# Flamingo block: the first batch's normalised tokens stay on chip, with new orders around the first expert pair and attention's fill

## The edit

- The transposes of the first batch's two tiles are evicted straight into `z_raw0` and `z_raw1_first`; they are neither stored nor loaded. The sums and splits for its expert are placed earlier, in tiles 2 to 7.
- The second norm is (x - mean) * rstd in one operation; the two operations that made `shift` are gone. `y_lo_of` is four operations instead of one.
- In the first pair, forms 5 and 6 stand ahead of the last tile's transposes, and ScalarE's evictions of these behind its ReLUs. The next pair's weight parts stand ahead of the first pair's ReLU "22" for each batch, its W2 splits behind. The router of the last batch moves behind the second pair's form 4 and to PSUM bank 7.
- In the later batches, the splits of z stand behind W2 chunks 20, 21 and 23 to 27 (`Z_AFTER`) instead of 24 to 30, and the first pair's `wb` behind 28 instead of 30.
- At attention's fill, the last score tile of the first batch precedes the last query product; three quarters of that product follow it and the last quarter, its eviction and its store come in the first head. The packs of batches 2 and 3 wait each for the stores of its own slots.

```diff
@@ -253,7 +252,7 @@
         Y_BANK = 7
-        ROUTE_BANK = (7, 7, 7, 0)
+        ROUTE_BANK = (7, 7, 7, 7)
@@ -285,6 +284,8 @@
         PAIRS = B * NP
+        Z_AFTER = tuple(NF + i for i in (4, 5, 7, 8, 9, 10, 11))
@@ -364,11 +365,11 @@
                 load_v(0, 1)
-                for i in range(4):
-                    sp.wait_ge(qk_stored[i], 16 * 2 * NT)
-                sp.wait_ge(v_stored, 16 * B)
                 for b in (2, 3):
+                    for i in (2 * b - 4, 2 * b - 3):
+                        sp.wait_ge(qk_stored[i], 16 * 2 * NT)
                     load_pack(0, b)
+                    sp.wait_ge(v_stored, 16 * B)
@@ -472,8 +473,6 @@
                                      min_val=0, max_val=NE - 1)
-            load_z(0, 0)
-            load_z(0, 1)
@@ -584,27 +583,33 @@
                 pool.wait_ge(y_hi_ready, t)
-                pool.tensor_tensor(y_hl[:, u, 1, :, :], y[:, u, :, :], raw(y_hl[:, u, 0, :, :]), ALU.subtract
-                                   ).then_inc(y_lo_ready, 1)
+                for ct in range(CT):
+                    last = pool.tensor_tensor(y_hl[:, u, 1, ct, :], y[:, u, ct, :], raw(y_hl[:, u, 0, ct, :]), ALU.subtract)
+                last.then_inc(y_lo_ready, 1)
...
                 wait_count(pool, wa_lo_ready, 2 * g)
-                s1, s2, s3, s4 = (w_sum[:, i, :] for i in range(4))
+                s1, s2, s3 = (w_sum[:, i, :] for i in range(3))
...
                 pool.tensor_tensor(s2, s1, w_raw_of(g, 0, 0), ALU.subtract).then_inc(w_sum_ready, 1)
+            def last_weight_sum(g):
+                if g >= PAIRS:
+                    return
...
                 pool.wait_ge(w_sum_ready, 4 * g + 3)
-                pool.tensor_tensor(s4, w_raw_of(g, 0, 1), s2, ALU.subtract).then_inc(w_sum_ready, 1)
+                pool.tensor_tensor(w_sum[:, 3, :], w_raw_of(g, 0, 1), w_sum[:, 2 - 1, :], ALU.subtract
+                                   ).then_inc(w_sum_ready, 1)
...
                 for u in range(HB):
-                    pool.wait_ge(z_loaded[u], 16 * (b + 1))
+                    pool.wait_ge(z_loaded[u], 16 * b)
@@ -620,22 +625,21 @@
                 pool.wait_ge(rstd3_ready, t + 1)
-                pool.tensor_tensor(shift[:, :], moments[:, :, 0], rstd[:, :], ALU.mult).then_inc(shift_ready, 1)
-                pool.wait_ge(shift_ready, 2 * t + 1)
-                pool.tensor_scalar(shift[:, :], shift[:, :], -1.0, 0.0, ALU.mult, ALU.add).then_inc(shift_ready, 1)
...
                     pool.wait_ge(pT_ready, 2 * ALL)
-                pool.wait_ge(shift_ready, 2 * t + 2)
                 for j in range(TT):
-                    last = pool.tensor_scalar(z2[:, j, :], x1[:, u, j, :], rstd[:, j:j + 1], shift[:, j:j + 1],
-                                              ALU.mult, ALU.add)
+                    last = pool.tensor_scalar(z2[:, j, :], x1[:, u, j, :], moments[:, j, 0:1], rstd[:, j:j + 1],
+                                              ALU.subtract, ALU.mult)
...
                     weight_sums(0)
+                    last_weight_sum(0)
+                if t == NT - 2:
+                    weight_sums(1)
@@ -657,7 +661,9 @@
                 for p in range(NP):
-                    weight_sums(NP * b + p + 1)
+                    if b or p:
+                        weight_sums(NP * b + p + 1)
+                    last_weight_sum(NP * b + p + 1)
@@ -745,7 +751,7 @@
                     if is_last(b, B) and u == HB - 1:
-                        for ot in range(CT):
+                        for ot in range(CT - 1):
@@ -802,8 +808,14 @@
                     late_exponent(h, t - 3)
+                    if h == 0 and g == 1:
+                        exponent(0, NQ - 1)
+                        take_hi(NT - 1, OUTS - 1, 2 * CT - 1)
...
                     late_exponent(h, t - 2)
+                    if h == 0 and g == 1:
+                        store(q_scr, NT - 1, B - 1, HB - 1, CT - 1, 2 * CT - 1)
@@ -861,7 +873,9 @@
                 act.wait_ge(z2T_ready, CT * t + ct + 1)
-                act.activation(z2T[:, t % HB, ct, :], bank[:, z2T_bank(t, ct), :], ACT.Copy,
+                to = z_raw(0, t)[:, ct, :] if t < HB else z2T[:, t % HB, ct, :]
+                act.activation(to, bank[:, z2T_bank(t, ct), :], ACT.Copy,
@@ -876,9 +890,9 @@
             def z_hi_of(b, k):
-                if k == 0:
-                    act.wait_ge(z_loaded[0], 16 * (b + 1))
-                    act.wait_ge(z_loaded[1], 16 * (b + 1))
+                if k == 0 and b:
+                    act.wait_ge(z_loaded[0], 16 * b)
+                    act.wait_ge(z_loaded[1], 16 * b)
@@ -924,11 +938,12 @@
                     y_hi_of(t + 2)
-                wait_count(act, z_stored[t % HB], 16 * (t // HB))
+                wait_count(act, z_stored[t % HB], 16 * (t // HB - 1))
...
                     take_z2(t, ct)
-                store_z2(t)
-                for k in {NT - 5: (0, 3), NT - 4: (1, 2), NT - 3: (4, 5), NT - 2: (6,)}.get(t, ()):
+                if t >= HB:
+                    store_z2(t)
+                for k in {2: (0, 3), 3: (1, 2), 4: (4, 5), 5: (6,)}.get(t, ()):
@@ -974,11 +989,6 @@
                     keep_first(g)
-                    if g == 0:
-                        for ct in range(CT):
-                            take_z2(NT - 1, ct)
-                        store_z2(NT - 1)
@@ -988,26 +998,36 @@
                             act.wait_ge(x1_stored[u], 16 * B)
-                            act.wait_ge(z_stored[u], 16 * B)
+                            act.wait_ge(z_stored[u], 16 * (B - 1))
...
                         act.wait_ge(z2T_ready, CT * NT)
+                    if p == 0:
+                        wa_hi_of(g + 1)
                     h_hi(g, "22")
-                    wa_hi_of(g + 1)
-                    w2_hi_of(b, 2 * p)
-                    w2_hi_of(b, 2 * p + 1)
+                    if p:
+                        wa_hi_of(g + 1)
+                        w2_hi_of(b, 2 * p)
+                        w2_hi_of(b, 2 * p + 1)
...
                     h_hi(g, "21")
+                    if g == 0:
+                        for ct in range(CT):
+                            take_z2(NT - 1, ct)
+                        store_z2(NT - 1)
+                    if p == 0:
+                        w2_hi_of(b, 0)
+                        w2_hi_of(b, 1)
...
                     if b + 1 < B:
-                        i = m - (NF + 8)
-                        if 0 <= i < NPROD:
-                            z_hi_of(b + 1, ORDER[i])
-                        if i == NPROD - 1:
+                        if m in Z_AFTER:
+                            z_hi_of(b + 1, ORDER[Z_AFTER.index(m)])
+                        if m == NF + 12:
@@ -1106,9 +1126,10 @@
                             add_bias(0, j)
-                        for ot in range(CT):
+                        for ot in range(CT - 1):
...
                             add_bias(0, 4 + ot)
+                        add_bias(0, 3 + CT)
@@ -1146,6 +1167,9 @@
                             add_bias(h, j)
+                    if h == 0 and g == 1:
+                        take_lo(NT - 1, OUTS - 1, 2 * CT - 1)
@@ -1180,8 +1204,7 @@
                     dve.wait_ge(wp_lo_ready, CT)
-                    for u in range(HB):
-                        dve.wait_ge(z_loaded[u], 16)
+                    dve.wait_ge(z2T_taken, HB * CT)
@@ -1250,10 +1273,10 @@
                         dve.bn_stats(stats[:, j - 1, :], x1[:, u, j - 1, :]).then_inc(stats3_ready, 1)
-                    for i in {(NT - 4, 0): (1,), (NT - 4, 1): (3,), (NT - 3, 2): (2,), (NT - 2, 1): (4,)}.get((t, j), ()):
+                    for i in {(3, 1): (1,), (3, 2): (3,), (4, 2): (2,), (5, 2): (4,)}.get((t, j), ()):
                         first_z_sum(i)
-                    for k in {(NT - 3, 0): (0,), (NT - 3, 1): (3,), (NT - 2, 0): (1,), (NT - 2, 2): (2,),
-                              (NT - 1, 0): (4,), (NT - 1, 1): (5,)}.get((t, j), ()):
+                    for k in {(4, 0): (0,), (4, 1): (3,), (5, 1): (1,), (6, 0): (2,), (6, 1): (4,), (6, 2): (5,),
+                              (7, 0): (6,)}.get((t, j), ()):
@@ -1261,7 +1284,7 @@
                 if t:
-                    dve.wait_ge(shift_ready, 2 * t - 1)
+                    dve.wait_ge(z2_ready, t)
@@ -1330,25 +1353,29 @@
                     sum_u2(g)
-                    if g == 0:
-                        z_lo_of(0, 6)
                     sum_u3(g)
+                    if g == 1:
+                        add_route(B - 1)
                     sum_h(g, "22")
+                    if p == 0:
+                        wa_lo_of(g + 1)
...
                         wb_lo_of(g)
-                    if g == 0:
-                        add_route(B - 1)
-                    if g == 1:
-                        choose(B - 1)
-                    wa_lo_of(g + 1)
-                    w2_lo_of(b, 2 * p)
-                    w2_lo_of(b, 2 * p + 1)
+                        wa_lo_of(g + 1)
```

(60 more changed lines are left out.)

## What the kernel has to compute

```python
# x, ctx: (4, 1024, 512) f32; 16 heads of 32; 8 experts of 512 -> 2048 -> 512
q, kv = layernorm(x) @ W_q, ctx @ W_kv
attn = softmax((q @ k.T + position_bias) / SCALE)          # per head, bias 1024 x 1024
x = x + tanh(g_xattn) * ((attn @ v) @ W_proj)
z = layernorm(x)
scores = z.mean(axis=1) @ Wr + br                          # one expert per batch
e = argmax(scores, axis=-1)
x = x + tanh(g_ffn) * (relu(z @ W1[e] + b1[e]) @ W2[e] + b2[e])
```

## Baseline

| | |
|---|---|
| time, median of 3 | 2046.78 us (2046.49 to 2049.44) |
| the profiled execution: its time, its span | 2045.69 us, 2043.9 us |
| TensorE matmul (PE) busy | 2005.0 us, 98% of the span |
| TensorE weight load (PEld) busy | 1598.7 us, 78% |
| VectorE (DVE) busy | 1573.0 us, 77% |
| ScalarE (ACT) busy | 1271.7 us, 62% |
| GpSimd (POOL) busy | 1075.0 us, 53% |
| chain that ended last | PE 89%, DVE 5%, POOL 2%, DMA 2%, ACT 2%, issue 1% |
| granted clock, mean | 0.996 |

### Profiler output for the unedited kernel

The page is one execution under the profiler, slowest core; times in us unless marked ns, Lnnn a source line. Parts: engine busy times, 40 slices in busy tenths (PEclk is TensorE's granted clock), DMA queues, the critical chain, the costliest instruction groups (busy, mean ns, idle before and its releaser), DMA issues.

```text
span 2043.9 us, 37475 instructions
## 1 busy us (share of the span) xinstructions
PE 2005.0 (98%) x13956; PEld 1598.7 (78%) x13956; DVE 1573.0 (77%) x2496; ACT 1271.7 (62%) x2295; POOL 1075.0 (53%) x1034
## 2 busy tenths in 40 slices
PE   9999989999999999999999999889999999999999
PEld 8888877777777777777777777677887887887887
DVE  6444559999999999999999994566767767767773
ACT  3322259999999999999999994343443434443441
POOL 1121237878778787877878785662342324315221
PEclk9999999999999999999999999999999999999999
DMA  8665677655565665556566544962253253234223
GB/s 301 214 229 200 215 237 196 178 139 150 151 173 150 180 182 138 147 155 172 151 176 184 142 100 152 350 209 103 63 174 114 69 180 93 83 118 156 84 72 114
DMA packets 151460, 326.50 MB, mean 160 GB/s; under 512 B 15602, under 2 KB 48370, under 8 KB 149234
## 3 DMA queue, kind: packets, MB, share of 16 engines
q1 hardware_dynamic: 119666, 264.34, 44.6%
q10 hardware_dynamic: 31616, 59.77, 7.9%
HBM read 248.56 MB, written 75.50 MB: 159 GB/s over the span
## 4 chain that ended last, share of the span: by engine, by line
PE 89%; DVE 5%; POOL 2%; DMA 2%; ACT 2%; issue 1%; SPq 0%; DVEq 0%; ACTq 0%; POOLq 0%
PE bank L1483 22%; PE bank L1640 14%; PE bank L1665 12%; PE bank L1380 12%; PE bank L1395 12%; PE bank L1501 12%; PE bank L1560 3%; DVE zop L1174 2%; DVE w_lo L1219 1%; DMA z_raw_first<-z_scr 1%; PE bank L1437 1%; POOL z L632 1%; DMA w_raw<-W 1%; PE bank L1579 0%; DMA xin<-x 0%
## 5 line engine op out<-in xcount | busy, mean ns | idle before, releaser
L1069 DVE CUSTOM_DVE_ANT_0 xs<-bank,bias_sb 128x1024 f32<-128x1024 f32 x512 | 609.8, 1220 | 30.3 <-PE bank L1395 29.8
L707 ACT ACTIVATE xs<-xs,exp_bias 128x1024 f32<-128x1024 f32 x512 | 582.8, 1146 | 13.4 <-DVE exp_bias L1069 13.4
L573 POOL TENSOR_SCALAR xs<-xs,inv_sum 128x1024 f32<-128x1024 f32 x512 | 570.7, 1128 | 25.2
L1483 PEld LDWEIGHTS bank<-ident,xs 128*128 128x128 f32 x4096 | 468.8, 141 | 104.5 <-issue 44.3
L1483 PE MATMUL bank<-ident,xs 128*128 128x128 f32 x4096 | 537.4, 274 | 6.7 <-ACT probsT L671 4.5
L1130 DVE COPY probsT<-bank 128x512 f32<-128x512 f32 x512 | 334.5, 685 | 23.4 <-PE bank L1483 23.4
L1395 PE MATMUL bank<-pack 128*128 128x512 f32 x1024 | 347.6, 430 | 0.1
L671 ACT ACTIVATE probsT<-bank 128x512 f32<-128x512 f32 x512 | 290.5, 595 | 75.5 <-PE bank L1483 66.6
L569 POOL TENSOR_TENSOR inv_sum<-row_sum,minus_one 128x2 f32<-128x2 f32 x256 | 179.1, 700 | 220.8 <-ACT xs L707 220.8
L1501 PE MATMUL bank<-probsT,v_sb 128*32 128x256 f32 x4096 | 247.3, 382 | 0.0
L1501 PEld LDWEIGHTS bank<-probsT,v_sb 128*32 128x32 f32 x4096 | 120.1, 109 | 87.6 <-issue 21.3
(11 more groups left out here) (147 smaller groups left out, 3185.1 us busy)
## 6 DMA issues: line engine op xcount, KB each, us to landing
bias_sb<-bias SPq DMA_DIRECT2D x128, 512.0 KB, 5.6
pack<-q_scr SPq DMA_DIRECT2D x128, 256.0 KB, 5.9
pack<-k_scr SPq DMA_DIRECT2D x128, 256.0 KB, 6.6
w_raw<-W SPq DMA_DIRECT2D x128, 256.0 KB, 2.8
k_scr<-qk_out ACTq DMA_DIRECT2D x32, 512.0 KB, 3.7
q_scr<-qk_out ACTq DMA_DIRECT2D x32, 512.0 KB, 7.6
w_raw<-W1c SPq DMA_DIRECT2D x32, 512.0 KB, 3.7
xin<-x SPq DMA_DIRECT2D x8, 1024.0 KB, 7.6
```

The costliest lines, as they stand in the source:

```text
L573: pool.tensor_scalar(xs[:, k, :], xs[:, k, :], inv_sum[:, k:k + 1], 0.0, ALU.mult, ALU.add).then_inc(normalised, 1)
L707: act.activation(xs[:, i, :], xs[:, i, :], ACT.Exp, bias=exp_bias[:, i:i + 1], scale=-1.0, accum_out=row_sum[:, i:i + 1]).then_inc(exp_rea ...
L1069: dve.tensor_tensor_reduce(out=xs[:, j % NX, :], in0=scores_bank(j), in1=bias_sb[:, qt, :], scale=-INV_SCALE, scalar=3.4e38, op0=ALU.add, ...
L1483: last = pe.transpose(bank[:, pT_bank(h3, j, half), k * P:(k + 1) * P], xs[:, j % NX, kt * P:(kt + 1) * P], ident[:, :])
```

## Timing with the edit

The kernel now needs 1.3% more time.

| | before | after |
|---|---|---|
| time, median | 2047.41 us (2046.49 to 2049.44) | 2073.93 us (2072.94 to 2076.58) |
| ratio to before, 95% interval | | 1.0130 (1.0113 to 1.0148) |
| span of the profiled execution | 2043.9 us | 2070.9 us |
| granted clock, mean | 0.996 | 0.988 |
| GpSimd busy | 1075.0 us | 1111.3 us |

The kernel became 1.3% slower. The first view is the waits of TensorE over the span after the change (total, times, longest, in us), as in the earlier trace rows.

A forecast was written before the change was run, and what follows sets the result against it. TensorE, busy for 98% of the span, was taken as the bound, so only its waits could be won: 11.0 + 2.5 + 4 + 1 = 18.5 us, giving 2028.5 us, between 2021.5 and 2037.

The forecast's parts named there:

- 2.5 us of shorter waits: Second norm, other three waits: removing two shift operations and making residual y in four pieces wins 2.5 of 3.3 us.
- The hand-overs between the later batches: Three later batch boundaries, 2.6 us of waits: counted as zero, earlier weight parts against z's splits close to their loads.
- the way to a slower end: Later boundaries: z's splits stop W2 splits until the load lands, 9.2 us each, giving 2056 us; slower had chance 0.05.
- Attention's fill: Start of attention: TensorE waits 4.5 us; VectorE does the same work in another order, so 1 us was counted.
- the read-back of the first batch's z with its clock: Between projection and first expert pair: removing the load wins waits of 6.8 and 2.4 us plus 1.8 us of clock, 11.0.
- 4 in the first pair: First expert pair: waits for ReLU (2.8 us) and route (3.4 us) fall, less new waits; 4 of 6.2 us counted.

## Looking back

### Why the prediction was wrong

The forecast was 2028.5 us, faster by 18.5 us; measured were 2073.9 us, slower by 26.5 us. Two steps failed, and the first decides the sign.

**The norm's operation was taken to cost what the old one did.** The forecast saw that two small operations on `shift` fall away and credited them as part of 2.5 us of shorter waits; with them put back TensorE's waits behind the norm were 0.5 us in all, so they had at most that to win. It gave no price to the operation on the whole tile, which changed as well: from x * rstd + shift (multiply, add) to (x - mean) * rstd (subtract, multiply) on GpSimd. On 128x512 the first took 774 ns and the second 2079 ns, four times in each of eight tiles. With the norm put back and all else of the change kept, the kernel took 2038.7 us, 35.2 us less than the changed kernel and faster than before. With the new norm alone in the kernel before, it took 2078.1 us, 30.6 us more. This is the main cause of the slow-down: TensorE's wait behind the norm was 27.5 us after the change and 0.5 us with the norm put back. On top of these 27.0 us TensorE was busy 13.9 us longer for the same matmuls (2018.8 against 2004.9 us), with a granted clock of 0.82 in one stretch of 50 us; its other waits were 6.5 us shorter. The subtract itself makes the difference: in a run with other forms of the norm by tile, one operation took 772 ns with add and multiply, and with a subtract at the quickest 2072 ns (subtract, multiply) and 2081 ns (multiply, subtract), also where the mean lay in a tile of its own (2083 ns). The longer norm costs so much because it stands in a ring: the transposes wait for the norm, the next tile's last projection step stands behind the first two groups of them, and the next norm waits for that step's statistics. In the kernel before, the norm was ready ahead of TensorE in the undisturbed tiles; after the change TensorE waited for it in all eight, and one turn from norm to norm took 20.0 us, where a tile had taken 13.1 us.

**The hand-overs between the later batches were counted as zero.** The forecast weighed shorter weight waits against z's splits that come close to their loads and cancelled them. It named the right mechanism, that the splits of z four W2 chunks earlier stop the W2 splits until the load lands, but only as the way to a slower end, at 9.2 us for each hand-over. It happened, in part: ScalarE stood 3.8 us at the load in the first hand-over, TensorE waited 3.3, 3.7 and 4.1 us at the three, and its next matmuls took up to 0.63 instead of 0.39 us each. With the norm put back, moving only these splits and the `wb` behind them to their old places took 13.4 us off, from 2038.7 to 2025.3 us, so 4.5 us for each hand-over, half of what the slower end had assumed. VectorE's part in it is drawn out as well: its split of z took 2.43 us and that of W2 2.83 us there, 1.21 and 0.68 us at their quickest, while GpSimd made two sums of z (2.40 and 3.21 us). The Trainium skill's page SBUF — State Buffer, section "SBUF: two separate sides", says that an operation of VectorE with two SBUF inputs and one of GpSimd exclude each other on a shared port for the whole operation; these durations agree with it, and no run here tried it apart.

**The rest of the sum was near, in part by luck.** With both steps undone (the small operations on `shift` are then back too) the kernel took 2025.3 us, 22.1 us below before, where the forecast had 18.5 us. The terms missed in both directions. By stretches of that run against before:
- Attention's fill brought 4.0 us (the split of y began at 1247.9 instead of 1251.9 us). The forecast had 1 us: TensorE's wait there for ScalarE's copies fell from 4.5 to 0.2 us. Which of the edits at the fill did it was not tried apart.
- Projection and the first pair brought 13.6 us (123.3 instead of 136.9 us), where the forecast had 17.5 us: 11.0 for the read-back of the first batch's z with its clock, 2.5 for the norm's other waits and 4 in the first pair. The waits behind the read-back (6.8 and 2.4 us; the 6.8 us stood before the transposes of the fifth tile, which the forecast called the fourth), for the ReLU (2.8 us) and for the route (3.4 us) are gone, and the norm's other waits fell from 3.3 to 0.5 us. Against them stand two new ones. Making the residual of y in four pieces does let VectorE in between, as the forecast said (an operation of VectorE on 128x1024 of z took 4.8 us beside the whole and up to 2.3 us beside the pieces), but at a price that it left out: 5.0 us of GpSimd for 4.6 us with nothing beside it, up to 7.0 us beside VectorE's work on z, 41.0 instead of 32.2 us in all; TensorE's waits behind it grew from 1.3 to 5.1 us. And the fourth form of the second pair waits 2.9 us for VectorE, as the forecast expected.
- The experts brought 2.8 us (652.3 instead of 655.1 us), where the forecast had nothing: the waits for the ReLU at the three later boundaries (2.6 us) are gone, and waits of 1.3 us for VectorE's sums came in their place.

So keeping z on chip and the new orders around the first pair were worth most of what was forecast of them; a slower instruction hidden in the same edit took 35 us, and work placed too early behind a load took 13 us.

### What to carry to other kernels

A change that rewrites a formula to save a small instruction also changes the large one: find the duration of exactly that form, engine, operations and shape, in a trace before counting the saving, and where no trace has it, give it a chance of being slower. Work that waits for a transfer costs nothing until it stands in front of work that the slowest engine needs next; look up when the load lands before moving it forward in a static queue. Two faults in one change can hide a good part: undoing them one by one left a kernel 22 us faster than before here.

### What the runs showed of the hardware

GpSimd's operation on a tile and two column operands (TENSOR_SCALAR, 128x512, f32) took 774 ns with multiply and add, 772 ns with add and multiply, 2079 ns with subtract and multiply, and 2081 ns at the quickest with multiply and subtract. The Trainium skill's GPSIMD Engine Reference, section "Elementwise — side-by-side cycle accounting", gives 769 ns as the best measured case of a loop over 512 elements; the quick forms agree with it, and the subtract forms take 2.7 times that. It isn't subtraction as such: on two tiles (TENSOR_TENSOR, 128x256) the sum at line 596 and the difference at line 597 of the changed kernel take the same time.

```profile
1364.78 0.73 POOL L596 TENSOR_TENSOR w_sum<-w_raw 128x256 f32<-128x256 f32 x1
1365.46 0.73 POOL L597 TENSOR_TENSOR w_sum<-w_raw 128x256 f32<-128x256 f32 x1
```

Why the subtract with a column operand is slow, no run here shows.
